# Block transposes around a 32x32 inverse as one 128-partition instruction each, with DMAs that put the blocks in place

## The edit

`TIN` and `TOUT` become one instruction of 128 partitions each. For `TIN` all quadrants then have to read the same columns, so after each `QK` piece SP copies columns 32 to 63 of the odd quadrants over their zero columns 0 to 31 (two DMAs of 32 rows, eight pairs, 32 floats), and `TIN` waits for these DMAs. `TOUT` writes into `blk` instead of `t_bd`, and SP copies the blocks from there onto the diagonal: four DMAs for the eight pairs of the first chunk (`tb_first`), four for the other 24 pairs (`tb_rest`). `B1` 0 waits for the first four, `B1` 1 for the others. Since the first 32 columns of `bm` no longer hold what they did, `B1` multiplies the last 96 columns only. SP now walks the lists like the other engines: the loads of weights move to the piece `WSO`, and that of `wo_s` to `WSO2`.

```diff
--- before.py
+++ after.py
@@ -73,9 +73,9 @@
     "C": dict(c_ps=1, c_tap=1, c_st=2, c_done=1, c_silu=1),
     "Z": dict(z_ps=1, z_silu=1),
     "QN": dict(nn_ps=1, nn_rd=1, dv=2, cr=1, rk=1, eq=1, coef=1),
-    "QK": dict(kk_ps=1, bm=1),
+    "QK": dict(kk_ps=1, bm=1, mv=32),
     "TIN": dict(tin=1),
-    "TOUT": dict(tout=1, cur=2),
+    "TOUT": dict(tout=1, cur=2, tb_first=64, tb_rest=64),
     "B1": dict(x_ps=1, x0a=1, x0d=1),
     "TR": dict(tr_ps=1, v_ev=1),
     "GV": dict(gv_ps=1, v2=1),
@@ -223,6 +223,7 @@
     sem = {e: outer.enter_context(nc.semaphore(e)) for e in per}
 
     passed = outer.enter_context(nc.semaphore("wait_passed"))
+    sp_passed = outer.enter_context(nc.semaphore("sp_wait_passed"))
     s_in = outer.enter_context(nc.semaphore("small_in"))
     s_mask = outer.enter_context(nc.semaphore("masks"))
     s_stat = outer.enter_context(nc.semaphore("ln_stats"))
@@ -395,28 +396,48 @@
         load_q(0)
         load_v(0)
         load_o(0)
-        for h in (1, 2):
-            sp.wait_ge(sem["wq_lo"], h)
-            load_q(h)
-            if h == 1:
-                sp.wait_ge(sem["wv_lo"], h)
-                load_v(h)
-
-        def load_rest(i, steps):
-            if steps >= 1:
-                sp.wait_ge(sem["wo_lo"], i + 1)
-                load_o(i + 1)
-            if steps >= 2:
-                sp.wait_ge(sem["wv_lo"], i + 2)
-                load_v(i + 2)
-            if steps == 3:
-                sp.wait_ge(sem["wq_lo"], i + 3)
-                load_q(i + 3)
-
-        with sp.Fori(0, HK - 3) as i:
-            load_rest(i, 3)
-        load_rest(HK - 3, 2)
-        load_rest(HK - 2, 1)
+
+        def run(name, i):
+            w, start = walk(name, i), name == "first"
+            loaded = 0
+            for kind, arg in w:
+                if kind == "WSQ" and start and not loaded:
+                    loaded += 1
+                    sp.wait_ge(sem["wq_lo"], w.at("wq_lo", 1))
+                    load_q(1)
+                elif kind == "WSO":
+                    if name == "body":
+                        sp.wait_ge(sem["wq_lo"], w.at("wq_lo"))
+                        sp.sem_inc(sp_passed, 1)
+                        load_q(i + 2)
+                    if name != "last":
+                        sp.wait_ge(sem["wv_lo"], w.at("wv_lo"))
+                        sp.sem_inc(sp_passed, 1)
+                        load_v(i + 1)
+                elif kind == "WSO2" and name != "last":
+                    sp.wait_ge(sem["wo_lo"], w.at("wo_lo", 1))
+                    sp.sem_inc(sp_passed, 1)
+                    load_o(i + 1)
+                elif kind == "QK":
+                    own = slice(arg * PPC, (arg + 1) * PPC)
+                    sp.wait_ge(sem["bm"], w.at("bm", 1))
+                    for q in (1, 3):
+                        rows = slice(q * HB, (q + 1) * HB)
+                        sp.dma_start(bm[rows, own, 0:HB], bm[rows, own, HB:S]).then_inc(sem["mv"], 16)
+                elif kind == "TOUT":
+                    sp.wait_ge(sem["tout"], w.at("tout", 1))
+                    sp.sem_inc(sp_passed, 1)
+                    if start:
+                        sp.wait_ge(s_gv, 10)
+                    else:
+                        sp.wait_ge(sem["x_ps"], w.at("x_ps"))
+                    for own, e in ((slice(0, PPC), "tb_first"), (slice(PPC, NPB), "tb_rest")):
+                        for q in range(4):
+                            rows = slice(q * HB, (q + 1) * HB)
+                            sp.dma_start(t_bd[rows, own, rows], blk[rows, :].rearrange("p (n s) -> p n s", s=HB)[:, own, :]
+                                         ).then_inc(sem[e], 16)
+
+        all_lists(sp, run)
 
 
     @block.tensor
@@ -549,9 +570,11 @@
                     c, bank = arg, bank_half(kind, arg)
                     if c == 0:
                         pe.wait_ge(sem["y"], w.base("y"))
-                        pe.wait_ge(sem["tout"], w.at("tout"))
+                    if c <= 1:
+                        e = "tb_rest" if c else "tb_first"
+                        pe.wait_ge(sem[e], w.at(e))
                     for j in range(PPC):
-                        mm = pe.matmul(bbank[:, bank, j, :], t_bd[:, c * PPC + j, :], bm[:, c * PPC + j, :],
+                        mm = pe.matmul(bbank[:, bank, j, HB:], t_bd[:, c * PPC + j, :], bm[:, c * PPC + j, HB:],
                                        start=True, stop=True)
                     mm.then_inc(sem["x_ps"], 1)
                 elif kind == "TR":
@@ -861,18 +884,16 @@
                                 coef[:, t, g:g + 1], decay[:, n:n + 1, :].to_broadcast([P, 2, S]), ALU.mult, ALU.mult)
                     ins.then_inc(sem["bm"], 1)
                 elif kind == "TIN":
-                    dve.wait_ge(sem["bm"], w.at("bm"))
-                    for q in range(4):
-                        half = (q % 2) * HB
-                        ins = dve.transpose(blk[q * HB:(q + 1) * HB, :].rearrange("p (t s) -> p t s", s=HB),
-                                            bm[q * HB:(q + 1) * HB, :, half:half + HB].rearrange("p n t -> p t n"))
-                    ins.then_inc(sem["tin"], 1)
+                    dve.wait_ge(sem["mv"], w.at("mv"))
+                    if not start:
+                        for e in ("tb_first", "tb_rest"):
+                            dve.wait_ge(sem[e], w.at(e))
+                    dve.transpose(blk[:].rearrange("p (t s) -> p t s", s=HB),
+                                  bm[:, :, 0:HB].rearrange("p n t -> p t n")).then_inc(sem["tin"], 1)
                 elif kind == "TOUT":
                     dve.wait_ge(sem["inv"], w.done("inv", f"INV{len(INV_PARTS) - 1}"))
-                    for q in range(4):
-                        ins = dve.transpose(t_bd[q * HB:(q + 1) * HB, :, q * HB:(q + 1) * HB].rearrange("p n s -> p s n"),
-                                            blk_inv[q * HB:(q + 1) * HB, :].rearrange("p (r s) -> p s r", s=HB))
-                    ins.then_inc(sem["tout"], 1)
+                    dve.transpose(blk[:].rearrange("p (n s) -> p s n", s=HB),
+                                  blk_inv[:].rearrange("p (r s) -> p s r", s=HB)).then_inc(sem["tout"], 1)
                 elif kind == "B1":
                     c, src = arg, bbank[:, turn[kind, arg]]
                     own = slice(c * PPC, (c + 1) * PPC)
```

## The computation

```python
def step(st, inp):
    qt, kt, vt, gt, bt = inp
    st = st * jnp.exp(gt)[..., None, None]
    pred = jnp.einsum('bhd,bhdv->bhv', kt, st)
    delta = (vt - pred) * bt[..., None]
    st = st + jnp.einsum('bhd,bhv->bhdv', kt, delta)
    ot = jnp.einsum('bhd,bhdv->bhv', qt, st)
    return (st, ot)
```

## Where the time went without the edit

| | us |
|---|---|
| median of 3 runs | 2828.41 (2825.41 to 2831.17) |
| profiled execution, first to last instruction (its span) | 2822.2 |
| of it, the 16 heads (start to 1960) | 1960 |
| of it, cross attention and experts | 862 |

### Profiler output for the unedited kernel

One profiled execution on the slowest core, in us unless ns is written; L12 is line 12 of the kernel. 1 busy time (PEld: TensorE's weight loads), 2 busy tenths in 40 slices (PEclk: granted clock), 3 DMA queues, 4 the chain that ended last, 5 costly groups with the idle time before them and its releaser, 6 DMA issues. The chain is left out here.

```text
span 2822.2 us, 50077 instructions
## 1 busy us (share of the span) xinstructions
PE 2198.1 (78%) x16224; PEld 1831.0 (65%) x16254; DVE 2034.6 (72%) x3600; ACT 1281.7 (45%) x3113; POOL 878.9 (31%) x1339
## 2 busy tenths in 40 slices
PE   4667888788779888887788888862388788887888
PEld 2466777677668767776677677762166665665666
DVE  5778888978878889788788897752464655646555
ACT  3345546456455464564554545431334333343333
POOL 2526346255263362552643625512000000000000
PEclk8889999999999999999899999986589899889899
DMA  2000000000000000000000000002312212122120
GB/s 58 5 5 16 11 4 11 4 15 11 4 15 11 4 11 4 15 11 4 15 11 4 11 4 12 1 1 57 93 44 57 51 47 66 43 56 52 46 64 5
DMA packets 71633, 67.70 MB, mean 24 GB/s; under 512 B 26814, under 2 KB 61342, under 8 KB 71582
## 3 DMA queue, kind: packets, MB, share of 16 engines
q1 hardware_dynamic: 71582, 67.06, 9.3%
HBM read 51.81 MB, written 14.68 MB: 24 GB/s over the span
## 5 line engine op out<-in xcount | busy, mean ns | idle before, releaser
L1002 POOL TENSOR_TENSOR blk_inv<-blk_inv,blk_tmp 128x31 f32<-128x31 f32 (+15 forms) x496 | 316.4, 638 | 38.9
L823 DVE SCALAR_TENSOR_TENSOR v_t<-cbank,cwv,v_t 128x504 f32<-128x504 f32 (+2 forms) x384 | 279.6, 732 | 39.2 <-ACT v_t L680 30.0
L823 DVE SCALAR_TENSOR_TENSOR kq<-cbank,cwq,kq 128x504 f32<-128x504 f32 (+2 forms) x384 | 279.1, 730 | 39.3 <-ACT kq L680 30.2
L981 POOL TENSOR_TENSOR knorm_next<-k,power 128x4 f32<-128x4 f32 x64 | 64.5, 1008 | 704.0 <-DVE k L839 704.0
L1000 POOL TENSOR_TENSOR blk_tmp<-blk,blk_inv 128x31 f32<-128x31 f32 (+15 forms) x496 | 264.4, 533 | 36.6
L554 PE MATMUL bbank<-bm,t_bd 128*128 128x128 f32 x1024 | 156.4, 316 | 149.3 <-DVE t_bd L873 135.9
L554 PEld LDWEIGHTS bbank<-bm,t_bd 128*128 128x128 f32 x1024 | 146.2, 226 | 156.5 <-DVE t_bd L873 114.9
L718 ACT ACTIVATE vals<-og 128x128 f32<-128x128 f32 x512 | 151.0, 296 | 204.2 <-DVE og L891 201.6
L1349 PE MATMUL sbank<-kpad,qst 128*128 128x512 f32 x256 | 121.9, 547 | 78.7 <-DVE mx L1575 48.0
L1693 POOL TENSOR_SCALAR rs<-mv 128x1 f32<-128x1 f32 x16 | 3.4, 213 | 567.3 <-DVE mv L1595 567.3
L873 DVE STREAM_TRANSPOSE t_bd<-blk_inv 32x1024 f32<-32x1024 f32 x64 | 139.1, 2174 | 43.6 <-POOL blk_inv L1002 42.9
(11 more groups left out here) (236 smaller groups left out, 6761.8 us busy)
## 6 DMA issues: line engine op xcount, KB each, us to landing
wv_raw<-in_L_attn_w_qkvz_dram SPq DMA_DIRECT2D x16, 512.0 KB, 3.4
kst<-k_stacks SPq DMA_DIRECT2D x64, 96.0 KB
qst<-q_stacks SPq DMA_DIRECT2D x64, 96.0 KB
kpad<-k_stacks SPq DMA_DIRECT2D x64, 96.0 KB
qpad<-q_stacks SPq DMA_DIRECT2D x64, 96.0 KB
wq_raw<-in_L_attn_w_qkvz_dram SPq DMA_DIRECT2D x16, 256.0 KB, 2.5
wo_s<-in_L_attn_w_o_dram SPq DMA_DIRECT2D x16, 256.0 KB, 2.6
k_stacks<-kq_hi SPq DMA_DIRECT2D x128, 32.0 KB
```

The costliest lines, as they stand in the source:

```text
L823: ins = dve.scalar_tensor_tensor(view[:, :, back:], proj[:, :, 0:S - back], taps[:, TAPS - 1 - back:TAPS - back], view[:, :, back:], ALU.m ...
L1002: ins = pool.tensor_tensor(inv[:, j + 1:, 0:upto], inv[:, j + 1:, 0:upto], tmp[:, 0:below, 0:upto], ALU.subtract)
```

## Forecast, written ahead of the run

A ring of waits in each head, with both transpose groups on it, bounds the kernel. Gains of 3.0 at `TIN` and 3.1 at `TOUT`, 6.1 us a head, 16 times, make 97 us: span 2725, median 2731, range 2692 to 2785.

## On the chip

Change in run time: -2.7%.

The changed kernel takes 2751.86 us (median of 4 runs, 2744.45 to 2752.6) against 2829.79 (4 runs, 2825.41 to 2832.8) in the same comparison: 0.9729 of the time before, interval 0.9709 to 0.9748. It is 78 us faster; 97 were forecast. The profiled execution took 2744.45 us, its span 2742.7. So 1.75 us lie around a span. That corrects the front's table and the prediction: their 6.2 us were for the most part an execution that was quicker than the median.

The account below looks back on a forecast made before the run.

Parts of the forecast that it names:

- their 6.2 us: Time around the profiled span, added to the forecast span of 2725 us to give the median of 2731.
- the ring: Chain of waits in one head: (a), the inverse paced by POOL, (c), then a stretch paced by DVE; 112.7 us.
- The rival in which 128 partitions take as long as four times 32: At both transposes: no transpose time saved, the DMA hops are loss, 99 us slower, 2927 us; chance 0.03.
- The hop in front of `TIN`: From the last scaling of `QK` 3 to `TIN`: SP wakes, issues two DMAs, the second lands; 2.7 us.
- The clip of 0.3 us: At `TIN`: gain taken as 3.0 us instead of 3.3, since `RS` follows PE's `TO` 1 and POOL waits for it.
- (a): The `TIN` part of a head, 8.04 us of DVE transposes while POOL and PE come to idle; forecast gain 3.0 us.
- the second rival: `TIN`'s gain does not pass on: POOL waits at its first `RS`, only (c) gains, 50 us, 2779; chance 0.08.
- The hop behind `TOUT`: From the end of `TOUT`'s transpose to `B1` 0: SP wakes, issues four DMAs, the last lands; 4.1 us.
- the rival in which they are dear: 128-byte DMA runs at both hops: no gain at 75 ns a run, 3028 us at 118 ns; chance 0.07.
- 96 columns: `B1` 0 on PE, a quarter fewer columns: 0.8 us if columns set the pace, 0.6 us a head taken.
- (c): From `TOUT`'s start through `B1` 0, `TR` 0 and `QK` 0 to DVE's first scaling; forecast gain 2.5+0.6 = 3.1 us.

Follow-up runs that it names:

- `last_copy_act`: The changed kernel, but ACT copies the last chunk's columns ahead of `TIN` instead of SP's two DMAs: 2747.19 us, 0.9728 of the time before the change.
- `tin_only`: The changed kernel with `TOUT` as before (four 32-partition transposes straight into `t_bd`), keeping `TIN`'s part and the 96 columns: 2776.3 us, 0.9825 of the time before.
- `b1_full`: The changed kernel with `B1` over all 128 columns again: 2740.5 us, 0.9703 of the time before the change.
- `after_again`: The changed kernel itself, unedited, measured once more beside later runs: 2748.83 us, 0.9737 of the time before the change.

## Afterwards

### Why the prediction was right, and what it mis-sized

The mechanism was right. Both groups of transposes lay on the ring, one instruction for four costs a quarter of the time, a DMA of some 2 us takes part of the gain back, and the rest of the ring keeps its length.

- **Transposes:** 2.0 and 2.2 us were forecast, 2.05 and 2.04 measured. The rival in which 128 partitions take as long as four times 32 fell.
- **The hop in front of `TIN`:** 2.7 forecast, 2.78 measured. The clip of 0.3 us that the forecast took off was not needed, so (a) gained 3.2 us, not 3.0. The clip exists, just beyond: `last_copy_act` took another 1.5 us from `TIN` and got nothing, by the very wait at `RS` that the second rival named. That rival was wrong for this change (`tin_only` gained 50 us) and right for any further gain there.
- **The hop behind `TOUT`:** 4.1 forecast, 4.1 measured; `B1` 0 starts 6.1 us after `TOUT` starts (forecast 6.3).
- **Short runs:** the rival in which they are dear fell. 768 runs land 0.4 us later than 256; shared evenly that is 32 more for each of 16 engines, an estimate of 12 ns each, where 75 were needed for no gain. `B1` 1 never waits. The rule by which a run under 512 bytes is read, modified and written back (the Trainium skill, "DMA: Bandwidth & Descriptors", Specifications) shows no surcharge that matters in these transfers within SBUF; its section Bandwidth, which spares them the penalty of small descriptors, fits better. Whether some of the 12 ns is a writing back stays open, since no longer runs were tried.
- **96 columns: the step that failed.** The forecast left open whether columns or weight loads set the pace, and took 0.6 us of (c) off without a row for it. `B1` 0 takes 3.73 us for 3.78, and `b1_full` shows that the columns give nothing. The earlier trace rows had a sign of it: the weight loads are busy as long as PE in the stretch of `B1` 0, 3.83 us each; with 96 columns it is 3.79 each. That they set the pace fits, but no run shows it by itself. From `B1` 0's start to the first scaling it was 6.27 us before; in the changed kernel it is 7.26 and 6.37 in the two heads shown (805.64-798.38, 912.48-906.11), and 5.9 in the third of the cycle: 6.5 in the mean. So the term is -0.2 instead of +0.6. What changes from head to head is how much of `TR` 0 and `QK` 0 still runs at the low clock. DVE's idle time before its copy of `B1` 0, forecast at some 3 us and measured at 4.1, comes of the same term.
- **Sum of the first stage:** (a) 0.2 and `B1` 0's start 0.16 better than forecast, the column term 0.8 worse: some 0.45 us a head, 16 times, 7 us. That is the difference between the 97 forecast and the 89.5 measured. The mean head of 106.9 us lies close to the 106.6 forecast because these errors go both ways.
- **The second stage, 10 us:** the forecast held it fixed. It is slower at a lower granted clock, with the same instructions; in `after_again` it is 897.8 us long at 0.83. Over all 13 profiles of this study its length goes with its clock, whatever the edit, from 881.7 us at 0.86 to 898.0 at 0.83; here the one where only `TOUT` changed and the one with ACT's copy:

```profile
1908.70:2790.40 881.70, 672.28 (x4210) 495.68 (x4210) 473.07 (x1156) 300.91 (x773) 38.40 (x94) 0.86 0.21 54
```

```profile
1847.00:2745.00 898.00, 692.32 (x4210) 517.48 (x4210) 473.62 (x1156) 301.93 (x773) 38.42 (x93) 0.83 0.21 53
```

PE is busy 20 us longer for the same 4210 matmuls in the second of these, and the stage is 16 us longer. Why the clock comes out differently was not settled.

The forecast of the span, 2725, thus missed the measured 2742.7 by 17.7 us: 7.5 from the first stage, 10.0 from the second, 0.2 from rounding. The median of 2751.9 lies 21 us above the forecast of 2731, within its range.

### What to carry to other kernels

When a long instruction ahead of an engine that waits is exchanged for a short one and a DMA, price the DMA by its issues in a row plus one landing, and look at once whether a second queue can issue half of them. An engine that idles just ahead of the work that everything waits for may start that work at half its clock: read the granted clock there before anything else, since work of no use in the gap was worth 29 us here, and cutting columns nothing. After a wait is shortened, the next shortening at the same place may be worth nothing: compare what follows it in both timelines with one common start, as `TO` 1 at 7.0 us shows.

### What the runs showed of the hardware that was not expected

A copy of 32x256 within SBUF took DVE 3.6 us instead of 0.28 whenever it began after POOL's 3.63 us instruction had begun, while ACT's two copies of the same columns took 0.84 us beside the same instruction. This agrees with the Trainium skill, "SBUF — State Buffer", Terms, on the port pair that VectorE and GpSimd share: one holds it for its whole instruction, and the other stands still until then. The transpose is not held in this way: in the timelines of `last_copy_act` it runs from 849.43 to 851.51, wholly beside POOL's instruction of 848.32 to 851.95, in its usual 2.08 us.

A float32 matmul with 128x128 weights showed the same median of 275 ns for 128 columns (`b1_full`) and for 96 (the changed kernel).
